# A two-layer graph network on one core: loads, rankings and a credit moved to other places in their queues

### What is the reference?

```python
def layer0(data, connectivity, W, b, src_proj, trg_proj):      # 8 heads of 64
    data1 = (data @ W.T + b).reshape(N, H, D)
    src = einsum('nhd,xhd->nh', data1, src_proj); trg = einsum('nhd,xhd->nh', data1, trg_proj)
    e = src.T[:, :, None] + trg.T[:, None, :]
    e = where(e >= 0, e, 0.01 * e) + connectivity[None]          # connectivity = adj
    return einsum('hnm,mhd->nhd', softmax(e, -1), data1).reshape(N, H * D)

def layer1(h, adj, Wks, Wqs, Wvs, Wo):                          # 8 heads of 64
    adj = maximum(adj, eye(N))
    atts = einsum('hqk,hmk->hqm', h @ Wqs, h @ Wks) / 8 - 1e16 * (1.0 - adj)[None]
    return einsum('hqm,hmk,hko->qo', softmax(atts, -1), h @ Wvs, Wo)

x = x + layer0(relu(layernorm(x)), adj, ...)
x = x + layer1(relu(layernorm(x)), adj, ...)
```

### What was edited?

Layer 0's projection issues the R loads after row chunk 4 instead of behind the last rankings, and ranks chunks 6 and 7 together in block 6. Layer 0's attention ranks each chunk two steps later. Layer 1's projection issues the loads of the first mask rows at its start instead of after block 0's stores, prepares them in block 1 instead of at the end of block 0, and loads the first queries and keys ahead of the stores of V. Layer 1's attention gives ScalarE's credit without waiting for the output weights, whose high and low halves are made in steps 30 and 31, and the load that reuses their buffer goes from step 28 to 36.

```diff
@@ -46,6 +46,8 @@
     CH = N // CW
     CHUNKS = SUB * CH
     ROW_RING = 2
+    R_LOAD = 4
+    RANKED = [[0], [1], [2], [3], [4], [5], [6, 7], []]
     PREFETCH = 3
     with ExitStack() as ctx:
         def sb(name, shape, dt=F32):
@@ -138,15 +140,16 @@
 
                     sp.wait_ge(s_rank, ci - ROW_RING + 1)
                 sp.dma_start(rows[:, ci % ROW_RING, :], DR["adj"][s * P:(s + 1) * P, c * CW:(c + 1) * CW]).then_inc(s_row[ci % ROW_RING], 16)
+                if ci == R_LOAD:
+                    sp.wait_ge(s_rout, 16)
+                    for hd in range(H):
+                        sp.dma_start(T["R"][:, 0, hd, :], DR["r"][hd, 0:QB].partition_broadcast(P)).then_inc(T["s_R"], 16)
             for k in range(PREFETCH):
                 src = DR["adjT"][k * 2 * P:(k + 1) * 2 * P, 0:QB]
                 sp.dma_start(T["stage"][:, k, :, :], src.rearrange("(m p) n -> p m n", p=P)).then_inc(T["s_stage"][k], 16)
             sp.wait_ge(s_amax, 1)
             sp.dma_start(DR["amax"][0:QB].rearrange("(t p) -> p t", p=P), T["amax"][:, 0:SUB],
                          allow_slow_non_contiguous=True).then_inc(s_amout, 16)
-            sp.wait_ge(s_rout, 16)
-            for hd in range(H):
-                sp.dma_start(T["R"][:, 0, hd, :], DR["r"][hd, 0:QB].partition_broadcast(P)).then_inc(T["s_R"], 16)
             sp.wait_ge(s_amout, 16)
             sp.dma_start(T["am"][:, 0, :], DR["amax"][0:QB].partition_broadcast(P)).then_inc(T["s_am"], 16)
 
@@ -263,8 +266,8 @@
                     statistics(g + 2)
                     norm(g + 2)
                 store_v(g, 2)
-                if g < CHUNKS:
-                    rank_chunk(g)
+                for ci in RANKED[g]:
+                    rank_chunk(ci)
                 store_v(g, 3)
 
         @block.scalar
@@ -393,7 +396,7 @@
     CW = N // 4
     CHUNKS = SUB * N // CW
     ROW_RING = 2
-    RANK_STEPS = [3 + 3 * ci // 2 for ci in range(CHUNKS)]
+    RANK_STEPS = [5 + 3 * ci // 2 for ci in range(CHUNKS)]
     ROW_LOADS = [4 + 3 * ci // 4 for ci in range(CHUNKS)]
     AMAX_LOAD = 15
     SW = N // 8
@@ -954,15 +957,14 @@
                 for s in range(SUB):
                     sp.dma_start(MR[:, s, :], DR["mr"][s * P:(s + 1) * P, :]).then_inc(s_MR[s], 16)
 
-            def load_first_queries():
-                for hp in range(2):
-
-                    sp.wait_ge(s_qout[hp], 32 * 2)
-                    for x in range(2):
-                        row = (2 * hp + x) * D
-                        for half in range(2):
-                            sp.dma_start(QA[half * D:(half + 1) * D, hp, x, :], DR["qh"][row:row + D, 0:QB]).then_inc(s_Q[hp], 16)
-                        sp.dma_start(QL[0:D, hp, x, :], DR["ql"][row:row + D, 0:QB]).then_inc(s_Q[hp], 16)
+            def load_first_queries(hp):
+
+                sp.wait_ge(s_qout[hp], 32 * 2)
+                for x in range(2):
+                    row = (2 * hp + x) * D
+                    for half in range(2):
+                        sp.dma_start(QA[half * D:(half + 1) * D, hp, x, :], DR["qh"][row:row + D, 0:QB]).then_inc(s_Q[hp], 16)
+                    sp.dma_start(QL[0:D, hp, x, :], DR["ql"][row:row + D, 0:QB]).then_inc(s_Q[hp], 16)
 
             def load_first_keys(c):
 
@@ -974,6 +976,7 @@
                     sp.dma_start(KA[0:D, 0, x, cols], DR["kh"][x * D:(x + 1) * D, cols]).then_inc(s_KA[0][c // 2], 16)
                     sp.dma_start(KA[D:P, 0, x, cols], DR["kl"][x * D:(x + 1) * D, cols]).then_inc(s_KA[0][c // 2], 16)
 
+            load_first_rows()
             for i in range(RING):
                 sp.sem_inc(s_qout[i], 32)
             sp.sem_inc(s_vout, 16 * SUB)
@@ -985,17 +988,14 @@
                     for half, tile in (("h", hi), ("l", lo)):
                         sp.dma_start(DR[to + half][row:row + P, bass.ds(g * QB, QB)], tile[:, i, :]).then_inc(s_qout[i], 16)
                 if g == 0:
-                    load_first_rows()
-                if g == NB - 1:
-                    load_first_keys(g)
+                    load_first_queries(0)
+                load_first_keys(g)
                 for s in range(SUB):
                     sp.wait_ge(s_v, g * SUB + (s + 3))
                     sp.dma_start(DR["v1"][:, bass.ds(g * QB + s * P, P), :].rearrange("h p k -> p h k"),
                                  vt[:, s, :, :].rearrange("p (h a) k -> p h (a k)", a=2)).then_inc(s_vout, 16)
                 if g == 0:
-                    load_first_queries()
-                if g < NB - 1:
-                    load_first_keys(g)
+                    load_first_queries(1)
             for i in range(RING):
                 sp.wait_ge(s_qout[i], 32 * (NB * PAIRS // RING + 1))
             sp.wait_ge(s_vout, 16 * SUB * (NB + 1))
@@ -1094,6 +1094,8 @@
                     nc.vector.scalar_tensor_tensor(out=lo[:, j % RING, :], in0=qp[j % 2][:, :], scalar=UNSCALE,
                                                    in1=hi[:, j % RING, :], op0=ALU.mult, op1=ALU.subtract).then_inc(s_lo, 1)
 
+                    if g == 1 and j == 0:
+                        first_mask_rows()
                     if g and j - 1 in FIRST_GUARDS:
                         for k in FIRST_GUARDS[j - 1]:
                             first_guard(g - 1, k)
@@ -1108,8 +1110,6 @@
                     nc.vector.scalar_tensor_tensor(out=vt[:, s, :, VL:VK], in0=vp[s % 2][:, :].rearrange("p (h k) -> p h k", h=H),
                                                    scalar=UNSCALE, in1=vt[:, s, :, 0:D], op0=ALU.mult,
                                                    op1=ALU.subtract).then_inc(s_v, 1)
-                if g == 0:
-                    first_mask_rows()
 
             in_blocks(dve, body)
             for k in range(PER_CHUNK):
@@ -1256,11 +1256,12 @@
     MASK_OPS = 2 + SUB
     FIRST_G, LAST_G, EXTRA_G = 1, 28, 14
     CROW_STEP = 30
+    HIGH_STEP, LOW_STEP = NT - 2, NT - 1
     MT_LATE = 10
     Q_STEP = 12
     K = D + 1
     O_SCALE = 16.0
-    COPY_STEP, NORM_STEP, TURN_STEP, BACK_STEP, WO_STEP, STORE_STEP = LAG, 3, 5, 7, 11, 28
+    COPY_STEP, NORM_STEP, TURN_STEP, BACK_STEP, WO_STEP, STORE_STEP = LAG, 3, 5, 7, 11, 36
     EXP_SCALE = 1.0 / (QK_SCALE * QK_SCALE * D ** 0.5)
 
     P_SHIFT = math.log(4096.0) / EXP_SCALE
@@ -1457,6 +1458,7 @@
                                 load_mr(sp, (nb + 1) % NB, s)
                         if step == STORE_STEP:
                             if first:
+
                                 sp.wait_ge(s_set, 4)
                             else:
                                 store(nb - 1)
@@ -1495,9 +1497,11 @@
 
         @block.scalar
         def _(act):
-            act.wait_ge(s_x, 16)
-            act.wait_ge(s_set, 2)
-            nc.scalar.activation(woS[:, 0, :, :], xr[:, :, :], ACT.Copy, scale=W_SCALE).then_inc(s_set, 1)
+            def high_output_weights():
+                act.wait_ge(s_x, 16)
+                act.wait_ge(s_set, 2)
+                nc.scalar.activation(woS[:, 0, :, :], xr[:, :, :], ACT.Copy, scale=W_SCALE).then_inc(s_set, 1)
+
             act.sem_inc(s_P, CREDIT)
             act.sem_inc(s_ac, 1)
 
@@ -1510,6 +1514,8 @@
             def body(nb, first):
                 for hp in range(HP):
                     for mb in range(NT):
+                        if first and hp * NT + mb == HIGH_STEP:
+                            high_output_weights()
                         if mb == COPY_STEP:
                             if hp:
                                 copy_acc(nb, hp - 1)
@@ -1630,10 +1636,11 @@
             merge_guards(0)
             dve.wait_ge(s_fill, 4 + 16)
             copy_crows(0, 0)
-            dve.wait_ge(s_x, 16)
-            dve.wait_ge(s_set, 3)
-            nc.vector.scalar_tensor_tensor(out=woS[:, 1, :, :], in0=xr[:, :, :], scalar=W_SCALE, in1=woS[:, 0, :, :],
-                                           op0=ALU.mult, op1=ALU.subtract).then_inc(s_set, 1)
+            def low_output_weights():
+                dve.wait_ge(s_x, 16)
+                dve.wait_ge(s_set, 3)
+                nc.vector.scalar_tensor_tensor(out=woS[:, 1, :, :], in0=xr[:, :, :], scalar=W_SCALE, in1=woS[:, 0, :, :],
+                                               op0=ALU.mult, op1=ALU.subtract).then_inc(s_set, 1)
 
             def body(nb, first):
                 for hp in range(HP):
@@ -1662,6 +1669,8 @@
                                 row = gi // (2 * MC) + 1
                                 count = nb * MASK_OPS + (MASK_OPS + 2 + row) if hp == HP - 1 and gi % (2 * MC) == 0 else None
                                 guard(nb * HP + (hp + 1), gi, count)
+                        if first and step == LOW_STEP:
+                            low_output_weights()
                         if mb == CROW_STEP:
                             copy_crows(nb * HP + (hp + 1), (hp + 1) % HP)
                         if step == SETUP_STEP:
```

### Where does the old version spend its time?

How to read it: one execution, slowest core, us unless ns; L and a number is a source line. 1 busy time by engine, 2 the same in 40 slices (tenths; PEclk the granted TensorE clock), 3 DMA queues, 4 the chain that set the end, 5 groups by cost and what they waited for, 6 DMA issues and landing times.

```text
span 4563.2 us, 111741 instructions
## 1 busy us (share of the span) xinstructions
PE 4340.7 (95%) x42956; PEld 2097.1 (46%) x42956; DVE 3659.2 (80%) x7790; ACT 3251.4 (71%) x6022; POOL 3423.3 (75%) x2955
## 2 busy tenths in 40 slices
PE   8699999999999978969999999999999999999998
PEld 4222222222222223425666656656656566566565
DVE  5498998989989854438888888878888878888886
ACT  5366666666666642318888878888878888888886
POOL 2466776677766740009999989989989999899897
PEclk9899999999999989989999999999999999999999
DMA  3566667667666535452333433433433334334333
GB/s 143 138 214 199 201 215 212 215 202 218 222 193 206 158 123 154 118 153 78 114 115 93 127 96 99 135 102 101 120 106 114 111 91 127 107 98 130 100 110 104
DMA packets 464215, 646.06 MB, mean 142 GB/s; under 512 B 49793, under 2 KB 273409, under 8 KB 453569
## 3 DMA queue, kind: packets, MB, share of 16 engines
q1 hardware_dynamic: 385248, 522.36, 37.4%
q10 hardware_dynamic: 73856, 100.83, 7.6%
q0 software_dynamic: 4576, 15.73, 1.2%
HBM read 528.38 MB, written 110.38 MB: 140 GB/s over the span
## 4 chain that ended last, share of the span: by engine, by line
PE 43%; POOL 7%; DVE 2%; ACT 2%; issue 2%; SPq 1%; DMA 0%; DVEq 0%; POOLq 0%; ACTq 0%
PE d_gd L1697 8%; PE d_sc L1713 7%; PE d_sc L1714 7%; POOL d_PL L1484 7%; PE d_sc L1716 4%; PE d_acc L1734 4%; PE d_acc L1736 4%; PE d_acc L1744 4%; PE d_misc L1762 2%; ACT d_PH L1530 1%; DVE d_junk L1570 1%; DVE d_sc L1658 1%; ACT d_PF L1526 0%; PE d_misc L1753 0%; SPq L1373 0%
## 5 line engine op out<-in xcount | busy, mean ns | idle before, releaser
L1484 POOL TENSOR_TENSOR d_PL<-d_PF,d_PH 128x512 f16<-128x512 f32 x2048 | 2314.3, 1165 | 206.1 <-ACT d_PH L1530 202.6
L1570 DVE CUSTOM_DVE_ANT_0 d_junk<-d_gd,d_MR 128x512 bf16<-128x512 f32 x2048 | 1395.7, 687 | 390.8 <-PE d_gd L1697 385.8
L1526 ACT ACTIVATE d_PF<-d_sc 128x512 f32<-128x512 f32 x2048 | 1261.5, 616 | 369.4 <-DVE d_sc L1658 284.3
L1530 ACT ACTIVATE d_PH<-d_sc 128x512 f16<-128x512 f32 x2048 | 1271.3, 621 | 0.0
L818 DVE SCALAR_TENSOR_TENSOR b_P<-R,u,b_A 128x512 f32<-128x512 f32 x1792 | 1195.2, 738 | 68.8 <-PE b_den L871 40.9
L864 PE MATMUL b_acc<-b_P,V 128*64 128x512 f32 x4096 | 956.6, 605 | 66.5 <-DVE b_P L818 58.1
L1713 PE MATMUL d_sc<-d_QA,d_KA 128*128 128x512 f16 x2048 | 776.9, 379 | 41.5 <-ACTq L1501 35.8
L1697 PE MATMUL d_gd<-d_KA,d_QA 128*128 128x512 f16 x2048 | 777.4, 380 | 5.8 <-DVE d_gm L1570 2.6
L1714 PE MATMUL d_sc<-d_QL,d_KB 128*128 128x512 f16 x2048 | 776.4, 379 | 0.0
L1734 PE MATMUL d_acc<-d_V,d_PH 128*128 128x65 f16 x8192 | 638.9, 192 | 1.7 <-ACT d_PH L1530 0.2
L1736 PE MATMUL d_acc<-d_V,d_PH 128*128 128x64 f16 x8192 | 639.8, 193 | 0.0
(11 more groups left out here) (140 smaller groups left out, 4061.6 us busy)
## 6 DMA issues: line engine op xcount, KB each, us to landing
d_V<-scratch_v SPq DMA_DIRECT2D x131, 520.0 KB, 4.3
stage<-in_adjT SPq DMA_DIRECT2D x128, 512.0 KB, 5.1
b_srow<-in_adj ACTq DMA_DIRECT2D x256, 256.0 KB, 4.2
b_rows<-in_adj SPq DMA_DIRECT2D x112, 512.0 KB, 6.6
d_MR<-scratch_mr SPq DMA_DIRECT2D x36, 1024.0 KB, 6.1
d_MT<-scratch_mt SPq DMA_DIRECT2D x35, 1024.0 KB, 6.3
d_KB<-scratch_kh SPq DMA_DIRECT2D x264, 128.0 KB, 3.2
d_KA<-scratch_kh SPq DMA_DIRECT2D x264, 128.0 KB, 3.0
```

The costliest lines, as they stand in the source:

```text
L1484: eng.tensor_tensor(PL[:, t % H_RING, :], PF[:, t % F_RING, :], PH[:, t % H_RING, :], ALU.subtract).then_inc(s_lowp if by_pool(t) else s_l ...
L1526: nc.scalar.activation(PF[:, t % F_RING, :], sc[(nb * TILES + t) % BANKS][:, :], ACT.Exp, scale=EXP_SCALE)
L1530: nc.scalar.activation(PH[:, t % H_RING, :], sc[(nb * TILES + t) % BANKS][:, :], ACT.Exp, scale=EXP_SCALE).then_inc(s_P, 1)
L1570: nc.vector.tensor_tensor_reduce(out=junk[:, gi % 2, :], in0=gd[gi % 2][:, :], in1=MR[:, s, c * QB:(c + 1) * QB], scale=1.0, scalar=-3.0e3 ...
```

### How fast was the old version?

| | before |
|---|---|
| median of 3 runs | 4567.05 us |
| profiled execution | 4565.15 us, span 4563.2 us |
| TensorE (PE) matmuls busy | 4340.7 us, 95% |
| VectorE (DVE) busy | 3659.2 us, 80% |
| GpSimd (POOL) busy | 3423.3 us, 75% |
| ScalarE (ACT) busy | 3251.4 us, 71% |
| PE idle before layer 0's products (L864) | 66.5 us, 58.1 of it released by VectorE's `b_P` |
| VectorE's idle time before its rankings (L793) | 58.7 us, all released by the loads of `b_rows` |

### What did the forecast say?

It took layer 0's attention to be paced by nearly always busy VectorE, other gains coming from stalls at stage starts and in layer 1's projection. 23 + 35 + 8 + 28 = 94 us; 4567 - 94 = 4473 us, 8 in 10 between 4448 and 4500.

### What happened to the run time?

The kernel after the change took 4496.8 us (median of 4 runs, 4490.06 to 4497.83), beside 4568.45 us before (4 runs, 4562.28 to 4575.08).

A forecast was written before the change was run, and what follows sets the result against it.

The forecast's parts named there:

- The fourth term: Layer 1's attention start: TensorE's 35.8 us wait for ScalarE's credit mostly goes, first scores needing only first groups; net 28 us.
- the waits for rows: Inside layer 0's attention: ranking two steps later covers VectorE's waits for each block's first adjacency rows; 35 of 58 us.
- layer 1's projection: Layer 1's projection: VectorE's 7.1 us stop for mask rows goes and keys come earlier; 8 us gained.
- The start of layer 0's attention: Layer 0's attention start: `am` lands earlier, so the row limit starts near 163 instead of 186 us; 23 us gained.
- the way to a slower kernel: Layer 0's attention: later rankings hold SyncE's queue, first tiles and `am` 15 us late seven times, 105 us; slower: chance 0.03.

### Why was the prediction right, and which terms were wrong?

The forecast was 94 us from four terms, and 72 us came. The kernel became faster because three stalls went: 22.3 us at the start of layer 0's attention, 27.2 us inside it and 15.3 us in layer 1's projection. The fourth term, ScalarE's credit, was counted with 28 us and brought 4 to 6; its mechanism was incomplete, and it alone is as large as the missing 22 us. The other errors nearly cancel: the waits for rows were put 8 us too high, layer 1's projection 7 us too low. That the time still fell inside the range, 3 us below its upper end, owes something to that cancelling.

**The start of layer 0's attention: 23 us forecast, 22.3 us in the profile and 22.5 us with this part alone.** The forecast read the queue: 15.35 us of R loads stood between the last ranking and the load of `am` (the row maxima), and GpSimd waited for `am` until 186.0 us. With R issued in the projection and the last ranking a block earlier, GpSimd began at 163.7 us and waited for no transfer. This wait reached the end in full. Moving R out of the way was not worth its 15.35 us, though. Before, the store of the maxima was issued at 160.56 us:

```profile
160.56 0.37 SPq L145 DMA_DIRECT2D scratch_amax<-amax  x1
```

The load of `am` followed 15.8 us behind it. After, the two stand at 148.93 and 158.21 us, and 9.3 us are left between them with no R there, because the load waits until the store has landed. Of the 18.2 us by which `am` is issued earlier, 11.6 are thus the earlier ranking and 6.5 the place of R; no run has the two apart.

**The waits for adjacency rows: 35 us forecast, 27 us in the profile and 29.4 us alone.** The wait itself was sized well. VectorE stood 58.7 us in all before its first rankings of a block, because the rows had not landed, and 35 of them were counted. When the first two row chunks of a block were loaded earlier, ahead of the block's R, and the rankings stayed where they were, the kernel before gained 35 us (38 us of the stage in the profile). Ranking later instead also makes `amax` late, and that gives some 10 us back. The timeline after, 310 to 345 us, shows the chain at the end of the first block:

```profile
322.70 0.38 SPq L503 DMA_DIRECT2D scratch_amax<-amax  x1
332.77 0.33 SPq L493 DMA_DIRECT2D am<-scratch_amax  x1
333.20 0.45 SPq L515 DMA_DIRECT2D stage<-in_adjT  x1
...
338.92 1.49 POOL L604 TENSOR_SCALAR b_rm<-am 128x512 f32<-128x512 f32 x1 [5.69 <-DMA am<-scratch_amax]
```

SyncE stores `amax`, holds its queue for 10 us until the store has landed, and only then loads `am` and the next block's first three pairs of tiles, one behind the other. GpSimd stands 5.69 us for `am` and passes the delay on to ScalarE and TensorE, whose idle time behind ScalarE's copies rose from 6.0 to 16.6 us over seven blocks. This is the chain that the forecast named as the way to a slower kernel, with 105 us; it is real and costs some 10.

Of the 27 us, 10.2 are not idle time in the profile: TensorE's busy time on these products fell from 956.6 to 946.4. Part of this is the granted clock. Before, TensorE waited for VectorE once in most blocks, and behind the wait the granted clock was 0.50 (the lower level, 1.2 GHz), from 403.7 to 407.1 us for instance. There sixteen of the products took 5.39 us behind a wait of 2.54 us; at full clock sixteen take 3.65 us. Past the stage's first products, a stretch at the lower level stands in six blocks before, in four after, and in none with the rows loaded early on the kernel after. How much of the 10 us it makes up is not shown. The page "Perfetto Trace Analysis" of the Trainium skill warns, ahead of its first section, that matmul busy time is a bad metric for how close a kernel is to its roofline (the hardware's limit), because matmuls are pipelined. This case agrees that it is a bad one, though it does not show the reason: with the rows loaded early the same 4096 matmuls were busy for 947.5 us, 1 us more than after the change, in a stage 10 us shorter.

**Layer 1's projection: 8 us forecast, 15.3 us in the profile and 18.6 us alone.** The forecast counted VectorE's visible wait of 7.1 us for mask rows and little for the keys, and left out what follows a wait. TensorE's timeline of the second block before:

```profile
1728.90 1.94 PE L1200 MATMUL c_tp<-identf,c_h 128*128 128x128 f32 x16 [1.43 <-issue]
1740.17 5.19 PE L1213 MATMUL c_qp<-c_hT,c_wqS 128*128 128x512 f16 x12 [9.33 <-DVE c_hT L1085]
1749.21 1.03 PE L1186 MATMUL c_tp<-d_KA,d_QA 128*128 128x512 f16 x2 [3.85 <-DMA d_KA<-scratch_kl]
1782.37 1.94 PE L1200 MATMUL c_tp<-identf,c_h 128*128 128x128 f32 x16 [1.43 <-issue]
```

and after:

```profile
1680.53 1.94 PE L1200 MATMUL c_tp<-identf,c_h 128*128 128x128 f32 x16 [1.43 <-issue]
1684.36 2.76 PE L1213 MATMUL c_qp<-c_hT,c_wqS 128*128 128x512 f16 x12 [1.90 <-DVE c_hT L1085]
1718.78 1.94 PE L1200 MATMUL c_tp<-identf,c_h 128*128 128x128 f32 x16 [1.43 <-issue]
```

The block took 53.5 us (1728.90 to 1782.37) and takes 38.3. The wait behind VectorE is 7.4 us shorter, the wait of 3.85 us for keys is gone, and the twelve matmuls behind the first wait take 2.76 instead of 5.19 us (another 1.4 us come from the matmuls behind the second). The windows of before show why: 0.64 of full clock was granted from 1738 to 1748 us, and 1.00 in the stretches of this block after the change. The first row is of before, the second of after:

```profile
core 0: us, PE busy (x) PEld busy (x) DVE busy (x) ACT busy (x) POOL busy (x), PEclk, DMA share, GB/s
...
1738.00:1748.00 10.00, 5.19 (x12) 1.65 (x12) 3.40 (x6) 0.60 (x1) 0.00 (x0) 0.64 0.93 151
...
1680.50:1690.00 9.50, 7.58 (x43) 4.30 (x44) 4.60 (x11) 2.66 (x5) 0.54 (x1) 1.00 1.09 179
```

With the mask rows' half alone the kernel gained 7.2 us: TensorE then reached the first guards sooner and its wait for the keys grew from 3.85 to 6.29 us.

**The credit: 28 us forecast, 4.3 us in the profile (30.1 gained, 25.8 given back) and 6.1 us alone. This is the step that failed.** ScalarE's credit, which lets TensorE begin the first scores, stood behind a 43.8 us wait for the output weights. The forecast asked what the first score needs, a mask group and a key group, and found both some 6 us into the wait; that was right, the first score came 30.1 us earlier. It then put the rest of the stage at no more than its old length plus the conversions of the weights, and did not ask what the following steps need. TensorE's old wait of 35.8 us had covered all the loads of this stage's start. In steps 1 to 4 TensorE also computes guards (products from which the row maxima are taken) for the second head pair, the first eight of which go over all 4096 keys, and SyncE's queue held these keys as the last load of each of four groups. TensorE's timeline after:

```profile
1961.33 0.59 PE L1722 MATMUL d_sc<-d_QA,d_KA 128*128 128x512 f16 x1 [5.49 <-DMA d_MT<-scratch_mt]
1966.11 0.58 PE L1706 MATMUL d_gd<-d_KA,d_QA 128*128 128x512 f16 x1 [1.20 <-DMA d_KA<-scratch_kl]
1974.62 0.61 PE L1706 MATMUL d_gd<-d_KA,d_QA 128*128 128x512 f16 x1 [5.37 <-DMA d_KA<-scratch_kl]
1983.68 0.61 PE L1706 MATMUL d_gd<-d_KA,d_QA 128*128 128x512 f16 x1 [4.58 <-DMA d_KA<-scratch_kl]
1992.01 0.61 PE L1706 MATMUL d_gd<-d_KA,d_QA 128*128 128x512 f16 x1 [4.24 <-DMA d_KA<-scratch_kl]
```

Each group of keys lets it go for one step and stops it again (15.4 us in four waits), and between the stops it runs at half clock or little more, as the windows after show:

```profile
core 0: us, PE busy (x) PEld busy (x) DVE busy (x) ACT busy (x) POOL busy (x), PEclk, DMA share, GB/s
1961.30:1970.00 8.70, 6.71 (x15) 1.92 (x15) 2.69 (x6) 4.84 (x10) 3.94 (x4) 0.50 1.06 287
1970.00:1980.00 10.00, 4.48 (x31) 2.20 (x31) 2.00 (x5) 2.32 (x5) 2.89 (x3) 0.50 1.08 277
1980.00:1990.00 10.00, 4.09 (x31) 2.20 (x31) 2.00 (x5) 2.39 (x5) 3.34 (x3) 0.64 1.07 266
1990.00:2000.00 10.00, 7.99 (x67) 4.33 (x68) 4.75 (x13) 3.34 (x7) 2.44 (x4) 0.66 0.24 73
2000.00:2010.00 10.00, 10.00 (x146) 6.29 (x145) 9.00 (x25) 8.90 (x18) 9.70 (x9) 1.00 0.35 90
```

That the order of the loads is the cause was shown by changing it and nothing else: with all keys of the second pair issued behind the first group of masks and values, the stage's first 30 steps took 71.2 instead of 94.5 us and the kernel 4465.8 us, though the same transfers kept the DMA engines busy (311 to 315 GB/s). The page "DMA: Bandwidth & Descriptors" of the Trainium skill says, in its section on queues, rings and completion order, that each DMA engine consumes the descriptors of a ring in order; the trace agrees, since the keys of a group became usable some 8 to 9 us apart, as the groups ahead of them went through.

The next 32 steps, which hold the conversions of the output weights, took 3.6 us more (79.0 against 75.4), where the forecast had allowed 2 us. With the conversions cut into four pieces each and made some steps earlier, these steps took 74.9 us.

### What carries over to other kernels?

A long wait at the start of a stage can also be the time in which the stage's data arrive, as here, where 25.8 of 30.1 us came back: before its removal is counted as gain, list what each of the first steps reads and where that stands in the load queue, and bring the queue into that order. When a consumer waits for a load and its own result is awaited too, try bringing the load forward before putting the consumer back: here the one gained 35 us and the other 29. And a wait of TensorE costs more than its length if the clock falls in it; count the slow matmuls behind it (2.4 us behind a wait of 9.3 in layer 1's projection).

### What did the runs show of the hardware that was not expected?

SyncE's time to issue eight loads of R differed with the place: 15.35 us at the end of layer 0's projection before the change, 4.10 us amid the projection after it, and 8.11 us early in the attention after it. Why is not shown.

The store of 512 row maxima, 2 KB in all, kept SyncE's queue for about 9 to 10 us before the load behind it could go (148.93 to 158.21 us, and 322.70 to 332.77 us), while the loads of 512 KB of adjacency landed in a median of 5.2 and 6.0 us.

In layer 1's attention after the change TensorE was busy for 4.48 of the 10 us from 1970 to 1980, between its waits for keys, and the granted clock was 0.50; beside DMA traffic of 311 to 315 GB/s, but without waits, with the keys put forward in the queue, it was 1.00.
